# Planning order in a causal attention: the first group's transposition of row maxima moves to just behind one unit of the next group's maxima

## The edit

In `plan`, the step T is put right behind the next task's first M for the first task (number 0) of either layer. Every later step is still picked by the offers, from the clocks that this leaves.

```diff
         if maxima and maxima[0][0] == "F":
             c.step(maxima.pop(0))
             turns.append(("T", c.out[-1][1]))
+            if c.out[-1][1] == 0:
+                c.step(maxima.pop(0))
+                c.step(turns.pop(0))
         while outs and (c.sums[outs[0][1]] <= c.act or not scores):
             c.step(outs.pop(0))
```

## The program it belongs to

```python
scores = jnp.einsum('bhqd,bhkd->bhqk', q, k) / math.sqrt(Hd)
scores = scores + causal[None, None]
attn = jax.nn.softmax(scores, axis=-1)      # needs the maximum of every row
out = jnp.einsum('bhqk,bhkd->bhqd', attn, v)
```

## Baseline

| | before |
|---|---|
| time, median of 3 runs (us) | 407.12 (404.58 to 407.16) |
| the profiled execution's time (us) | 411.21 |
| its span, core 1, the slowest (us) | 409.4 |
| spans of the other cores (us) | 395.1 to 401.9 |
| granted TensorE clock, core 1 / the others | 0.924 / 0.951 to 0.960 |
| PE busy | 365.8 us, 89% |
| DVE busy | 248.8 us, 61% |
| ACT busy | 165.5 us, 40% |

### Profiler output for the unedited kernel

How to read it: one execution, slowest core, us unless ns; L and a number is a source line. 1 busy time by engine, 2 the same in 40 slices (tenths; PEclk the granted TensorE clock), 3 DMA queues, 4 the chain that set the end, 5 groups by cost and what they waited for, 6 DMA issues and landing times.

```text
span 409.4 us, 6876 instructions; the slowest of 8 cores (395.1 to 409.4 us)
## 1 busy us (share of the span) xinstructions
PE 365.8 (89%) x2782; PEld 208.8 (51%) x2782; DVE 248.8 (61%) x440; ACT 165.5 (40%) x227; POOL 77.7 (19%) x150
## 2 busy tenths in 40 slices
PE   8899759999898999989998999989987499999984
PEld 3454525544343433457776765766653144544643
DVE  2655796988889890343266434453239588885274
ACT  1445304565756679741011232131220256578122
POOL 6486230211101032232202000010000000000074
PEclk9899967999999999999999999995576689999999
DMA  7260000000004201022719400000020000000001
GB/s 200 61 190 0 2 3 3 13 19 17 18 3 108 89 18 55 14 74 76 213 38 264 163 0 0 2 0 2 0 51 2 2 2 3 3 2 4 2 0 51
DMA packets 14909, 18.09 MB, mean 44 GB/s; under 512 B 4269, under 2 KB 10221, under 8 KB 14878
## 3 DMA queue, kind: packets, MB, share of 16 engines
q1 hardware_dynamic: 13214, 15.48, 13.4%
q0 software_dynamic: 1664, 2.17, 2.0%
HBM read 15.22 MB, written 0.66 MB: 39 GB/s over the span
## 4 chain that ended last, share of the span: by engine, by line
PE 62%; DVE 13%; ACT 7%; SPq 5%; DMA 5%; issue 4%; POOL 3%; POOLq 0%; ACTq 0%; DVEq 0%
PE psum L1090 11%; DVE tops L1134 8%; PE psum L891 7%; PE psum L1077 7%; PE psum L1033 7%; ACT prob L1111 6%; PE psum L1498 6%; PE psum L1056 5%; PE psum L908 5%; PE psum L935 4%; PE psum L1516 3%; POOL rstd L490 2%; PE psum L1296 2%; SPq L623 2%; SPq L625 2%
## 5 line engine op out<-in xcount | busy, mean ns | idle before, releaser
L1111 ACT ACTIVATE prob<-psum 128x1024 f32<-128x1024 f32 (+3 forms) x128 | 110.3, 892 | 92.2 <-PE psum L1077 91.1
L1134 DVE TENSOR_REDUCE tops<-psum 128x2 f32<-128x1024 f32 (+3 forms) x120 | 132.9, 1150 | 23.8 <-PE psum L1056 23.4
L1056 PE MATMUL psum<-kT,qT 64*128 64x512 f32 (+3 forms) x288 | 60.5, 448 | 2.5 <-DVE tops L1134 1.3
L1090 PE MATMUL psum<-prob,val 128*32 128x512 f32 (+7 forms) x640 | 61.6, 465 | 0.9 <-ACT prob L1111 0.9
L1077 PE MATMUL psum<-qT,kT 64*128 64x512 f32 (+7 forms) x320 | 57.6, 400 | 2.5 <-DVE tops L1134 1.5
L489 POOL TENSOR_SCALAR shifted<-moments 128x1 f32<-128x1 f32 (+2 forms) x23 | 5.0, 219 | 200.8 <-DVE moments L476 200.2
L1033 PE MATMUL psum<-later_keys,eyes 64*128 64x256 bf16 (+2 forms) x288 | 29.5, 286 | 9.4 <-DVE tops L1134 4.5
L1033 PE MATMUL psum<-earlier_queries,eyes 64*128 64x128 bf16 (+2 forms) x384 | 28.1, 226 | 10.0 <-DMA qT<-topT 6.7
L1056 PEld LDWEIGHTS psum<-kT,qT 64*128 64x128 f32 x288 | 29.2, 208 | 15.1 <-ACT prob L1111 6.1
L891 PE MATMUL psum<-normT,w_qkv 128*128 128x512 f32 (+2 forms) x80 | 33.4, 558 | 1.9 <-ACT normT L826 1.9
L1077 PEld LDWEIGHTS psum<-qT,kT 64*128 64x128 f32 x320 | 28.5, 193 | 12.4 <-DVE tops L1134 7.1
(11 more groups left out here) (118 smaller groups left out, 418.9 us busy)
## 6 DMA issues: line engine op xcount, KB each, us to landing
prob<-in_w_in SPq DMA_DIRECT2D x14, 256.0 KB, 4.7
prob<-in_w_down SPq DMA_DIRECT2D x14, 128.0 KB, 5.8
w_qkv<-in_w_qkv SPq DMA_DIRECT2D x2, 768.0 KB, 7.5
w_qkv<-in_w_in SPq DMA_DIRECT2D x6, 256.0 KB, 4.6
x<-in_x SPq DMA_DIRECT2D x2, 512.0 KB, 7.2
norm<-heads POOLq DMA_DIRECT2D x32, 32.0 KB, 1.8
scratch<-in_w_down SPq DMA_DIRECT2D x8, 128.0 KB, 4.9
normT<-inverses POOLq DMA_DIRECT2D x4, 256.0 KB, 3.9
```

What stands on the lines that cost most here:

```text
L1056: last = nc.tensor.matmul(psum[:, slot_bank(s) + half, (a - a0) * keys:(a - a0 + 1) * keys], qT[halves[half], g, qc, a, j * P:(j + 1) * P] ...
L1090: last = nc.tensor.matmul(accs[h * VW:(h + 1) * VW, k % 2, q0 - qc * C:C], val[:, g, kb, h * VW:(h + 1) * VW], prob[:, v % PROBS, h // 2, ...
L1111: nc.scalar.activation(prob[:, v % PROBS, a0:a0 + per, :, 0:q1 - q0].rearrange("p a h q -> p h a q"), psum[:, slot_bank(s):slot_bank(s) + ...
L1134: nc.vector.reduce_max(tops[:, k, 0 if masked else 1, :, a0:a0 + per, j], psum[:, slot_bank(s):slot_bank(s) + 2, 0:per * keys] .rearrange( ...
```

## On the chip

The edit cost 3.8% of the run time.

| | before | after |
|---|---|---|
| time, median (us) | 407.14 (404.58 to 412.12) | 423.25 (418.62 to 434.72) |
| ratio, 95% interval | | 1.0379 (1.0249 to 1.051) |
| the profiled execution's time / span of its slowest core (us) | 411.21 / 409.4 | 418.62 / 416.8 |
| spans of all cores (us) | 395.1 to 409.4 | 410.7 to 416.8 |
| layer-0 attention, eight cores (us) | 129.8 to 130.7 | 143.0 to 144.5 |

A forecast was written before the change was run, and what follows sets the result against it. The prediction took PE's missing work, with PE and DVE running close together, to bound the stage more than one latency; 0.4 + 0.3 + 0.7 = 1.4 us off gave 405.8 us, within 402.5 to 409.2.

The forecast's parts named there:

- The first scores start earlier: Layer 0: first scores about 2.5 us earlier, near 59.1; layer 1: about 2.2 us sooner, wait ending near 322.1.
- Most of it is not kept, 0.4 and 0.3 us remain: PE idles until the split: about 2.1 of 2.5 us (layer 0) and 1.9 of 2.2 (layer 1) charged.
- The full clock returns sooner and gives back 0.7 us: Clock still 0.50 at 64 to 67 us; with denser PE, 1.5 us sooner would give back about 0.7 us.
- The later order costs nothing in the likely case, and at worst two units of 1.16 us in each layer (411.8 us): Strongest opposite case: VectorE starves, and the new order keeps it two 1.16 us units behind in both layers: about 411.8 us.

## Looking back

### Why the prediction was wrong

The prediction was 405.8 us, within 402.5 to 409.2, as a sum of small gains (407.12 less 1.4, which is 405.7); measured were 423.25 us against 407.14. In both layers of the kernel the attention works task by task: a task's maxima are made, transposed and placed before its scores can be made, and the edit moves the first task's transposition forward. Point by point.

**The first scores start earlier: right.** It forecast 2.5 us in layer 0 and 2.2 us in layer 1. Measured from the first maxima, they came at 11.4 instead of 13.9 us and at 17.1 instead of 19.3 us on core 0.

**Most of it is not kept, 0.4 and 0.3 us remain: near for layer 0, too small for layer 1, if the order stays.** With only the transposition moved and all other steps in the old order, layer 0 took 128.9 to 131.1 us, as before (129.8 to 130.7), and layer 1 about 78 instead of 80.4 us. There units of maxima do fit into the DMA's latency: PE's idle time ahead of the first scores fell from 4.74 to 1.48 us.

**The full clock returns sooner and gives back 0.7 us: right that it returns sooner.** Over the eight cores the clock was half until 17.1 to 20.1 us after the first maxima before, and until 15.3 to 17.2 us after. What that gave back was not measured by itself, and the later fall of the clock, which the prediction did not have, took more.

**The later order costs nothing in the likely case, and at worst two units of 1.16 us in each layer (411.8 us): this step failed.** It treated a greedy planner (one that picks each next step by its present clocks) as if it would keep its sequence after one step is moved, and priced the exception at the place of the edit. The measured loss lies 40 us behind it. The main cause is the new order of the later steps: with the scores released early, the planner lets them and the value products of tasks 0 to 3 run ahead of the maxima of task 4, the first of the large tasks with 14 units instead of 6. When task 3's scores are used up, ScalarE has nothing for 13.78 us, and PE only follows VectorE's reductions. Layer 0 grew by 13 us, from 130.1 to 143.2 us on core 0. With the new order kept and the first transposition put back by two units, layer 0 still took 144.4 to 146.4 us; the early transposition in the old order left it at 128.9 to 131.1. With the edit in place and the planner's constant for how early scores are taken lowered from 1.2 to 0.8, it took 131.1 to 132.0 us and the gap was gone. In layer 1 the new order costs about 4 us against the 2.5 us of the early transposition, which leaves the 2 us that the edit applied in layer 1 alone also showed (82.2 against 80.4 us).

How the 13.1 us build up, from VectorE's copies on core 0 of the two kernels, counted from the first maxima:

| copy of the transposed maxima (us) | before | after | gained or lost since the row above |
|---|---|---|---|
| task 0 | 10.7 | 8.2 | 2.5 gained |
| task 4 | 51.1 | 57.2 | 8.6 lost |
| task 6 | 89.9 | 96.5 | 0.5 lost |
| task 7 | 106.6 | 117.0 | 3.8 lost |
| end of the value products | 130.1 | 143.2 | 2.7 lost |

The 8.6 us belong to the stretch that ends in the gap, and the clock has no part in them: with PE kept busy there and the clock full, task 4's copy came at 57.4 us. The 0.5 us are a sum of two things, 3.2 us or more lost to the low clock and a gain, since four of task 5's units of maxima instead of one now stand ahead of task 4's copy. The 3.8 and 2.7 us are later places of the same order, at full clock on this core; the kernel with the constant lowered lost 2.8 us in the last row as well (task 7's copy at 105.7, end at 132.0 us), having been 0.9 us ahead until then. What causes those two rows was not isolated.

**The clock is not the main cause.** It fell to 0.50 at 100 to 104 us for 13.7 us on five cores and 20.5 us on three, after PE's wait for VectorE had grown to 0.5 us and more ahead of nearly every unit. Matmuls of zeros in the gap left 3.4 us of low clock on core 0. The stretch from task 4's copy to task 5's then took 17.35 instead of 20.53 us, the layer 140.3 instead of 143.2 us, and ScalarE still waited 13.5 us. The low clock that was left can hide 1.7 us more, so the clock's share on this core is 3.2 to 4.9 of 13.1 us, an estimate from these rows. The Trainium skill, TensorE: Matmul & The Clock Gate, section Terms, puts the penalty of a low clock at the throttled time times the missing share of the clock. By that page 20 us at half clock would be an estimate of 10 us. The runs put it at no more than 4.9 us, so the measurement decides: PE was busy for 16.38 of the 20.53 us at a granted clock of 0.59 and still waited in the rest, and only part of its slowness reached the end. Near the end of the layer, where PE is busy for 23.7 of 26.2 us, 3.4 us of low clock made 26.2 us into 27.7 to 27.9, so there nearly all of its slowness, half of 3.4 us, reached the end.

**It could have been read.** Executing the planner alone, its clock of PE ends at these times (us), beside the medians of the measured attention lengths:

| | planner, layer 0 | measured | planner, layer 1 | measured |
|---|---|---|---|---|
| before | 124.7 | 130.1 | 80.3 | 80.4 |
| changed | 130.8 | 143.2 | 81.3 | 82.2 |
| first transposition alone moved | 124.8 | 130.4 | 77.8 | 77.9 |
| new order, first transposition late (layer 0) | 133.0 | 145.7 | 81.3 | 82.2 |
| changed, scores held back | 127.1 | 131.4 | 81.3 | 82.1 |

Its list of steps shows the gap outright: ScalarE's modelled clock stands at 43.9 us from the last scores of task 3 to the first of task 4, which ends at 58.1. The planner makes this plan although its clocks say that it is 6.1 us worse, since it weighs only the next step's start and urgency, never the end. These clocks give the direction and about half of the 13.1 us, not the size.

### What to carry to other kernels

In a kernel whose order comes from a greedy planner, an edit of one step is an edit of everything behind it: compare the two lists of steps, look for the longest stretch in which an engine gets no step, and read the planner's own end time before pricing the edit by the rows around it. If a local move is what is wanted, freeze the old order and move that step alone; here that kept layer 0 at 130 us and shortened layer 1 by 2 to 3 us, though at the kernel's level the runs did not resolve it. Where tasks grow in size along the kernel, look at whether the work that prepares a large task is spread over the small tasks ahead of it; here getting ahead on the small ones left ScalarE without work for 13.78 us. A constant that was chosen for one order is not neutral in another: lowering it took 11.8 us off the changed layer 0, while by the planner's clocks it would add 5.4 us to the old one.

### What the runs showed of the hardware

Filling PE's waits moved the fall of the clock rather than preventing it: with matmuls of zeros in the gap, up to 107 to 110 us, it fell at 110 to 115 us instead of 100 to 104, and with further ones behind each unit up to 119 to 122 us it stayed at 1.0 until it fell, between 174 and 179 us, for 3.4 us on all eight cores.

What a low clock costs depends on what PE has to do in it. Where PE and VectorE each have idle time, between the copies of the transposed maxima of tasks 4 and 5 (VectorE busy for 13.6 to 13.7 us in each case), the stretch took 20.3 to 20.5 us on the cores of the changed kernel with 20.5 us of low clock in and ahead of it, 18.2 to 18.5 us on those with 13.7, and with the fillers in the gap 19.7 to 19.8 us with 10.2 and 17.1 to 17.7 us with 3.4. The same 10.2 to 10.7 us of low clock within the stretch thus cost at least 1.2 us less when they began 3 us ahead of the copy (18.2 to 18.5 us) than when they began 5 to 6 us behind it (19.7 to 19.8 us). At the end of the layer, where PE is busy nine tenths of the time, 3.4 us of low clock made 26.2 us into 27.7 to 27.9.
